# Norms of eight heads at a time, their bound inside VectorE's product, and the copies of turned weights on ScalarE

## The chip, the core and the metric

The kernel runs on one core of a Trainium2 chip. The core has five engines that run their own instruction streams in order and wait for one another through semaphores: TensorE (PE; its weight loads are shown apart as PEld), VectorE (DVE), ScalarE (ACT), GpSimd (POOL) and the engine that issues the DMAs (SP). The metric is the device time of one execution in microseconds.

## What is computed

Four blocks follow one another with residuals: an attention, an FP4 feed-forward, a second attention, and a stack of six layers, each a local attention over windows of 32 tokens and a gated feed-forward. Only the six layers are touched. Per layer and head of width 64, over 2048 tokens of width 128 and 16 heads:

```python
def l2norm(t):
    return t / jnp.maximum(jnp.linalg.norm(t, axis=-1, keepdims=True), 1e-12)
...
q = l2norm(q) * qs
k = l2norm(k) * ksc
q = q * cos * scale + rotate_half(q) * sin * scale
k = k * cos * inv + rotate_half(k) * sin * inv
sim = jnp.einsum('bhwie,bhwje->bhwij', bq, bk2) * QK_SCALE
attn = jax.nn.softmax(jnp.where(mask, -jnp.finfo(sim.dtype).max, sim), -1)
out = jnp.einsum('bhwij,bhwje->bhwie', attn, bv2)
return out @ Wo          # then + x, then the gated feed-forward + x
```

## The kernel before

The first three blocks are a program of their own and stay as they are. The function `layers` holds the six layers: five turns of a loop and the sixth written out. In it each engine has one list of instructions in an order written by hand, and semaphores alone tie the lists together.

A layer has two parts. `attend` goes over NT = 16 tiles of 128 tokens, T = 0 to 15, in a software pipeline: while tile T is scored, the queries (i = 0) and keys (i = 1) of the tiles ahead are projected, normed and rotated, and the weights of tile T-1 are turned and multiplied with the values. `forward` goes over four chunks of 512 tokens, and projects and norms the first queries and keys of the next layer on the way.

For one projection of queries or keys of a tile (1024 columns, two PSUM banks b = 0, 1 of eight heads each) the chain is this:

- PE `project` (line 1264) writes two banks. It may overwrite a bank when `normalise` has read the one before from it.
- ACT `squares` (line 1485) squares each bank.
- DVE `sum_squares` (line 1644) sums them, one reduction for each eight heads.
- ACT `inverse_norms` waits for both sums, then runs three instructions on all 16 heads: a Relu that takes the bound off (line 1491), an Ln that adds it again (1493) and an Exp (1495). Each waits for the one before.
- DVE `normalise` waits for the Exp and multiplies each bank with its heads' inverse norms (line 1655, twice).
- DVE `cosines` (1663) and POOL `rotate` (1201, 1202) multiply with the two tables. They are added on POOL for queries (1208) and on DVE for keys (1671), and PE `turn` (1280) transposes the sum.

For the softmax and the values of a tile: PE `scores` (1298), DVE `maxima` (1677) and `subtract` (1683), ACT `exponentials` (1523), DVE `sums` (1690, 1692), POOL `normalise_weights` (1225). Then PE `turn_weights` (1313) transposes the weights, in two halves f = 0, 1 of four pairs of heads each. Each transposed half is copied from PSUM to `wT` in two pieces, partitions 0 to 63 and 64 to 127. Before the change ACT `place_low` copies the lower piece of both halves (line 1531) and the upper piece of f = 1 (1530), and DVE `place_high` copies the upper piece of f = 0 (1699). PE `values` (1332) waits for the copies of its half; for f = 0 that is both `low` and `high`. ACT `store_o` (1539) and PE `out_project` (1344) end the tile.

The orders written by hand are these, for a tile in mid-layer. PE: turn(T, 0 and 1), out_project(T-2), turn(T, 2 and 3), project keys of T+1, turn_weights(T-1), scores(T), values(T-1), project queries of T+2, project values of T+1. DVE: residual(T-2), sum_squares of T+1's keys, place_high(T-1), normalise T+1's keys, maxima, subtract, sum_squares of T+2's queries, cosines and add_rotated for T+1's keys, sums, normalise and cosines of T+2's queries. ACT: store_qk(T), squares of T+1's keys, place_low(T-1, 0), inverse_norms of T+1's keys, place_low(T-1, 1), store_o(T-1), squares of T+2's queries, exponentials, inverse_norms of T+2's queries, store_values(T+1).

Of the kernel before, what the change touches and what calls it, by code (L numbers as in the profile page):

```python
# [10 lines left out]
ALU = mybir.AluOpType  # L11
ACT = mybir.ActivationFunctionType
AX = mybir.AxisListType

P = 128
N = 2048
NT = N // P
# [4 lines left out]
EPS = 1e-5  # L22
# [1022 lines left out]
WIN = 32  # L1045
LD = 64
LH = 16
HALF = LH // 2
# [7 lines left out]
LN_RANGE = 2.0 ** 24  # L1056
NORM_MIN = 1e-12
START = 1
O_START = 4
# [9 lines left out]
PT_BANK = [7, 5]  # L1069
# [6 lines left out]
def layers(nc, t, a):  # L1076
# [4 lines left out]
    with ExitStack() as ctx:  # L1081
        s = semaphores(ctx, nc, "l_", "w_qkv w_tab w_o w_mlp xs tab a_ready v_ready square total root qn cosine v_done rotated "
                       "t_ready t_free s_ready nmax sub exp_done sums rcp normed p_ready low high earlier_even earlier_odd "
                       "o_ready o_free y_ready added mean centred varied ln_sq rstd xn gate gelu up hidden y log bound clear seen")
        sb = lambda name, shape, dt=F32: ctx.enter_context(nc.sbuf_tensor("l_" + name, shape, dt))
        X, ps = t.X, t.ps
# [11 lines left out]
        norm = sb("norm", [P, 3, LH])  # L1098
# [30 lines left out]
        with nc.Block() as block:  # L1129
# [115 lines left out]
            def _(e):  # L1245
# [71 lines left out]
                def values(l, T, f):  # L1317
# [3 lines left out]
                    if f == 0:  # L1321
                        e.wait_ge(s.high, n + 1)
                    if f == 0:
                        e.wait_ge(earlier[T % 2], START + (l * (NT // 2) + T // 2 + 1) * 32)
# [150 lines left out]
            def _(e):  # L1475
# [12 lines left out]
                def inverse_norms(l, T, i):  # L1488
                    n = (l * NT + T) * 2 + i
                    e.wait_ge(s.total, START + 2 * n + 2)  # L1490
                    e.activation(norm[:, 1, :], norm[:, 0, :], ACT.Relu, bias=const[:, 4:5]).then_inc(s.root, 1)
                    e.wait_ge(s.root, 3 * n + 1)
                    e.activation(norm[:, 1, :], norm[:, 1, :], ACT.Ln, bias=const[:, 0:1], scale=LN_RANGE).then_inc(s.root, 1)
                    e.wait_ge(s.root, 3 * n + 2)
                    e.activation(norm[:, 2, :], norm[:, 1, :], ACT.Exp, bias=const[:, 1:2], scale=-0.5).then_inc(s.root, 1)  # L1495
# [29 lines left out]
                def place_low(l, T, f):  # L1525

                    n = l * NT + T
                    e.wait_ge(s.p_ready, 2 * n + f + 1)
                    if f:
                        e.copy(wT[LD:P, 16:32, 1, :], ps[LD:P, PT_BANK[1], :].rearrange("p (m q) -> p m q", q=WIN))  # L1530
                    e.copy(wT[0:LD, 16 * f:16 * f + 16, 0, :], ps[0:LD, PT_BANK[f], :].rearrange("p (m q) -> p m q", q=WIN))\  # L1531
                        .then_inc(s.low, 1)
# [101 lines left out]
            def _(e):  # L1634
# [11 lines left out]
                def normalise(l, T, i):  # L1646
                    n = (l * NT + T) * 2 + i
                    e.wait_ge(s.root, 3 * n + 3)
# [4 lines left out]
                    for b in range(2):  # L1653
                        heads = slice(HALF * b, HALF * (b + 1))
                        e.tensor_tensor(qn[:, i, heads, :], ps[:, b, :].rearrange("p (h d) -> p h d", h=HALF),  # L1655
                                        norm[:, 2, heads].unsqueeze(2).to_broadcast([P, HALF, LD]), ALU.mult).then_inc(s.qn, 1)
# [37 lines left out]
                def place_high(l, T, f):  # L1694

                    n = l * NT + T
                    e.wait_ge(s.p_ready, 2 * n + f + 1)
                    e.wait_ge(s.o_ready, O_START + 2 * n - 1 + f)
                    e.tensor_copy(wT[LD:P, 16 * f:16 * f + 16, 1, :],
                                  ps[LD:P, PT_BANK[f], :].rearrange("p (m q) -> p m q", q=WIN)).then_inc(s.high, 1)  # L1700

# [15 lines left out]
                def attend(l):  # L1717
                    for T in range(NT):
# [5 lines left out]
                        if T:  # L1724
                            place_high(l, T - 1, 0)
# [16 lines left out]
                    place_high(l, NT - 1, 0)  # L1742
# [74 lines left out]
def tables():  # L1817
# [29 lines left out]
    const = np.zeros((P, 5), np.float32)  # L1847
    const[:, 4] = -NORM_MIN ** 2
    const[:, 0], const[:, 1], const[:, 2] = NORM_MIN ** 2 * LN_RANGE, 0.5 * np.log(LN_RANGE), EPS
# [10 lines left out]
def program(nc, a, out):  # L1860
    with ExitStack() as outer:
# [17 lines left out]
        t.const = t.early[:, SCALES + 4 * LD:SCALES + 4 * LD + 5]  # L1879
# [71 lines left out]
```

## Time and profile before

| | |
|---|---|
| three runs | 3169.4, 3179.58 and 3195.48 us, median 3179.58 us |
| the profiled execution | 3166.38 us, its span 3164.6 us |
| mean granted TensorE clock | 0.968 of full speed |
| the six layers | from about 1340 us of the span to its end |
| a tile of `attend` in mid-layer | 15.47 us |
| a layer, from the first maximum of one to that of the next | about 300 us |

A profile row of a timeline gives the start in the span, the duration (of all instructions that it merges), engine, line, operation, what it writes and reads, and how many instructions it merges. In brackets stands how long the engine stood idle before it and who released it. The engines' pipelines overlap a little, so that a row may start just before the end of the one ahead of it.

### The profile page before, as it was taken

Reading aid. Unit: us, or ns where it says so; the run is one execution under the profiler, and the core shown is the slowest. Engines: PE = TensorE matmul, PEld = TensorE weight load, DVE = VectorE, ACT = ScalarE, POOL = GpSimd, SP = SyncE. Lnnn points to the kernel's source line nnn. Section 1 sums busy time; section 2 is a strip of 40 time slices with the busy share of each in tenths; the row PEclk is TensorE's granted clock in tenths of the full one; section 3 lists DMA queues with packets and bytes.
Section 4 is the critical chain, followed back from the end, with each engine's and each line's share of the span. In section 5 each row is a group of like instructions: output and inputs, shape, how many; then the busy total and the mean of one; then the engine's idle time right before and its main releaser. Section 6 shows DMA issues by size and latency. Waiting matters only on the chain. (4 is left out here: it accounts for less than half of the span.)

```text
span 3164.6 us, 74279 instructions
## 1 busy us (share of the span) xinstructions
PE 2810.0 (89%) x29085; PEld 1575.4 (50%) x29181; DVE 2600.2 (82%) x3866; ACT 2207.2 (70%) x3498; POOL 1358.5 (43%) x818
## 2 busy tenths in 40 slices
PE   3999898998988789779998998998899899998998
PEld 1233333333433333356656664666467657655764
DVE  4999889888788779379968995998699779968995
ACT  2377777677666667668867876887688668867884
POOL 0200433424224210066636663666466546645661
PEclk8699999999999999889999999999999999999999
DMA  3200001010010210011111111111111111111110
GB/s 113 67 2 1 1 8 31 1 38 1 9 32 2 46 42 2 11 35 35 35 49 36 35 35 43 42 35 56 29 35 35 56 29 35 38 46 35 37 39 21
DMA packets 62995, 101.21 MB, mean 32 GB/s; under 512 B 20450, under 2 KB 45216, under 8 KB 61472
## 3 DMA queue, kind: packets, MB, share of 16 engines
q1 hardware_dynamic: 62636, 96.26, 11.2%
q8 instruction: 245, 4.01, 0.5%
q14 instruction: 114, 0.93, 0.1%
HBM read 38.30 MB, written 7.34 MB: 14 GB/s over the span
## 5 line engine op out<-in xcount | busy, mean ns | idle before, releaser
L914 DVE TENSOR_REDUCE a_part<-ps 128x1 f32<-128x512 f32 (+3 forms) x1664 | 985.4, 652 | 155.4 <-PE ps L594 148.5
L890 ACT ACTIVATE a_Pb<-ps 128x1024 f32<-128x1024 f32 (+3 forms) x832 | 762.8, 974 | 348.3 <-PE ps L760 346.9
L1264 PE MATMUL ps<-early 128*128 128x512 f32 x1152 | 563.5, 623 | 89.1 <-DVE l_qn L1655 70.7
L1201 POOL TENSOR_TENSOR l_sine<-l_qn,stack 128x512 f32<-128x512 f32 x192 | 344.2, 1793 | 220.9 <-DVE l_qn L1655 213.6
L1225 POOL TENSOR_TENSOR l_weights<-l_weights,l_rcp 128x1024 f32<-128x1024 f32 x96 | 182.5, 1901 | 495.9 <-DVE l_rcp L1692 495.9
L594 PE MATMUL ps<-stack,a_QS 48*128 48x512 bf16 x1024 | 313.2, 405 | 74.0 <-DMA a_QS<-pieces 32.0
L1264 PEld LDWEIGHTS ps<-early 128*128 128x128 f32 x1152 | 207.7, 194 | 317.1 <-issue 130.5
L1644 DVE TENSOR_REDUCE l_norm<-l_square 128x8 f32<-128x512 f32 x384 | 253.6, 683 | 100.4 <-ACT l_square L1485 92.5
L1485 ACT ACTIVATE l_square<-ps 128x512 f32<-128x512 f32 x384 | 228.0, 596 | 107.1 <-PE ps L1264 102.4
L1655 DVE TENSOR_TENSOR l_qn<-ps,l_norm 128x512 f32<-128x512 f32 x384 | 246.5, 684 | 56.5 <-ACT l_norm L1495 56.1
L1663 DVE TENSOR_TENSOR l_cosine<-l_qn,stack 128x1024 f32<-128x1024 f32 x192 | 286.3, 1491 | 4.1
L644 PE MATMUL ps<-a_Pb,V 128*32 128x256 f32 (+1 forms) x3968 | 280.1, 399 | 0.0
L594 PEld LDWEIGHTS ps<-stack,a_QS 48*128 48x128 bf16 x1024 | 76.0, 94 | 346.7 <-DVE a_part L914 266.3
L1202 POOL TENSOR_TENSOR l_sine<-l_qn,stack 128x512 f32<-128x512 f32 x192 | 243.1, 1266 | 0.0
L1208 POOL TENSOR_TENSOR l_hat<-l_cosine,l_sine 128x1024 f32<-128x1024 f32 x96 | 227.3, 2368 | 22.1 <-POOL l_sine L1202 19.1
L1298 PE MATMUL ps<-l_kT,l_qT 128*64 128x64 f32 x6144 | 221.2, 225 | 14.0
L1280 PE MATMUL ps<-ident,l_hat 128*128 128x128 f32 x1536 | 205.9, 278 | 23.1 <-DVE early L1762 7.5
L493 POOL TENSOR_TENSOR a_xc<-x,a_stat 128x512 f32<-128x512 f32 x12 | 12.5, 1038 | 488.0 <-DVE a_stat L971 488.0
L1298 PEld LDWEIGHTS ps<-l_kT,l_qT 128*64 128x64 f32 x6144 | 194.8, 138 | 54.5 <-issue 54.5
L1280 PEld LDWEIGHTS ps<-ident,l_hat 128*128 128x128 f32 x1536 | 180.6, 143 | 79.2 <-issue 65.4
L1332 PE MATMUL ps<-l_wT,l_V_earlier 128*64 128x64 f32 x3072 | 193.2, 225 | 3.0 <-ACT l_wT L1531 2.4
L1344 PE MATMUL ps<-l_oT,l_w_o 128*128 128x128 f32 x1536 | 188.2, 276 | 4.1 <-ACT l_oT L1539 4.1
(215 smaller groups left out, 5001.5 us busy)
## 6 DMA issues: line engine op xcount, KB each, us to landing
l_V_earlier<-l_V SPq DMA_DIRECT2D x96, 384.0 KB, 3.5
l_V_earlier<-l_V SPq DMA_DIRECT2D x96, 128.0 KB, 3.3
early<-in_L_ffn_Wqkv_dram SPq DMA_DIRECT2D x6, 1536.0 KB, 8.2
a_QS<-pieces SPq DMA_DIRECT2D x96, 64.0 KB
pieces<-a_piece SPq DMA_DIRECT2D x6, 512.0 KB, 2.6
pieces<-early SPq DMA_DIRECT2D x12, 256.0 KB, 2.7
a_KS<-pieces SPq DMA_DIRECT2D x48, 64.0 KB
l_w_o<-in_L_ffn_Wo_dram SPq DMA_DIRECT2D x6, 512.0 KB, 4.0
```

Source lines behind the costliest of these rows:

```text
L594: mm = e.matmul(bank[:, 0:width], QS[rows, c, pair, qt * P:(qt + 1) * P], KS[A][rows, pair, b * CH:b * CH + width], start=not masked, stop ...
L644: mm = e.matmul(O[32 * h:32 * h + 32, lo:hi], V[A][:, kt, at:at + 32], Pb[:, n % 2, h, lo:hi], start=(kt == 0), stop=(kt == tiles_of(u) - ...
L890: e.activation(Pb[:, n % 2, 2 * p:2 * p + 2, lo:CH], ps[:, 2 * p:2 * p + 2, lo:CH], ACT.Exp)\
L914: e.tensor_reduce(part[:, u % 2, column(h, qt), b:b + 1], bank[:, 0:width], AX.X, ALU.max)\
L1201: e.tensor_tensor(sine[:, :, 0:ROT], swap[:, :, ROT:LD], table[:, :, 0:ROT], ALU.mult).then_inc(s.rotated, 1)
L1202: e.tensor_tensor(sine[:, :, ROT:LD], swap[:, :, 0:ROT], table[:, :, ROT:LD], ALU.mult).then_inc(s.rotated, 1)
L1264: e.matmul(ps[:, (V_BANK[T] if i == 2 else 0) + b, :], XS[:, T * P:(T + 1) * P], w_qkv[:, at:at + CH], start=True, stop=True).then_inc(s.v ...
L1280: tr = e.transpose(ps[:, TURN_BANK[r], j * P:(j + 1) * P], hat[:, i, at:at + P], t.ident[:, :])
L1298: mm = e.matmul(ps[half:half + LD, bank, at:at + LD], qT[:, T % 2, j, w, :, :], kT[:, T % 2, j, WIN * w:WIN * (w + 2)], start=False, stop= ...
L1644: e.tensor_reduce(norm[:, 0, heads], square[:, heads, :], AX.X, ALU.add).then_inc(s.total, 1)
L1655: e.tensor_tensor(qn[:, i, heads, :], ps[:, b, :].rearrange("p (h d) -> p h d", h=HALF), norm[:, 2, heads].unsqueeze(2).to_broadcast([P, H ...
L1663: e.tensor_tensor(cosine[:, i, :, :], qn[:, i, :, :], tab[:, 2 * i, T, :].unsqueeze(1).to_broadcast([P, LH, LD]), ALU.mult).then_inc(s.cos ...
```

## The change

Three things are changed in `layers`.

First, `inverse_norms` runs for each eight heads: an Ln and an Exp for bank 0 when its sum is there, then an Ln and an Exp for bank 1. The Relu is gone; four instructions of 128x8 stand where three of 128x16 stood.

Second, `normalise` is a scalar_tensor_tensor for each bank: it takes the smaller of the inverse norm and 1/NORM_MIN and multiplies it with the projection. It waits for the Exp of its own bank. The small number that the Ln adds is lowered to keep the logarithm finite.

Third, `place_high` and its semaphore `high` are gone. ACT `place_low` copies both pieces of both halves, and PE `values` waits for `low` alone.

```diff
                 def inverse_norms(l, T, i):
-                    n = (l * NT + T) * 2 + i
-                    e.wait_ge(s.total, START + 2 * n + 2)
-                    e.activation(norm[:, 1, :], norm[:, 0, :], ACT.Relu, bias=const[:, 4:5]).then_inc(s.root, 1)
-                    e.wait_ge(s.root, 3 * n + 1)
-                    e.activation(norm[:, 1, :], norm[:, 1, :], ACT.Ln, bias=const[:, 0:1], scale=LN_RANGE).then_inc(s.root, 1)
-                    e.wait_ge(s.root, 3 * n + 2)
-                    e.activation(norm[:, 2, :], norm[:, 1, :], ACT.Exp, bias=const[:, 1:2], scale=-0.5).then_inc(s.root, 1)
+                    for b in range(2):
+                        n = ((l * NT + T) * 2 + i) * 2 + b
+                        heads = slice(HALF * b, HALF * (b + 1))
+                        e.wait_ge(s.total, START + n + 1)
+                        e.activation(norm[:, 1, heads], norm[:, 0, heads], ACT.Ln, bias=const[:, 0:1], scale=LN_RANGE).then_inc(s.root, 1)
+                        e.wait_ge(s.root, 2 * n + 1)
+                        e.activation(norm[:, 2, heads], norm[:, 1, heads], ACT.Exp, bias=const[:, 1:2], scale=-0.5).then_inc(s.root, 1)
...
                 def place_low(l, T, f):
...
-                    if f:
-                        e.copy(wT[LD:P, 16:32, 1, :], ps[LD:P, PT_BANK[1], :].rearrange("p (m q) -> p m q", q=WIN))
+                    e.copy(wT[LD:P, 16 * f:16 * f + 16, 1, :], ps[LD:P, PT_BANK[f], :].rearrange("p (m q) -> p m q", q=WIN))
                     e.copy(wT[0:LD, 16 * f:16 * f + 16, 0, :], ps[0:LD, PT_BANK[f], :].rearrange("p (m q) -> p m q", q=WIN))\
                         .then_inc(s.low, 1)
...
                 def normalise(l, T, i):
                     n = (l * NT + T) * 2 + i
-                    e.wait_ge(s.root, 3 * n + 3)
...
                     for b in range(2):
                         heads = slice(HALF * b, HALF * (b + 1))
-                        e.tensor_tensor(qn[:, i, heads, :], ps[:, b, :].rearrange("p (h d) -> p h d", h=HALF),
-                                        norm[:, 2, heads].unsqueeze(2).to_broadcast([P, HALF, LD]), ALU.mult).then_inc(s.qn, 1)
+                        e.wait_ge(s.root, 4 * n + 2 * b + 2)
+                        e.scalar_tensor_tensor(out=qn[:, i, heads, :], in0=norm[:, 2, heads].unsqueeze(2).to_broadcast([P, HALF, LD]),
+                                               scalar=1.0 / NORM_MIN, in1=ps[:, b, :].rearrange("p (h d) -> p h d", h=HALF),
+                                               op0=ALU.min, op1=ALU.mult).then_inc(s.qn, 1)
...
-                def place_high(l, T, f):
-
-                    n = l * NT + T
-                    e.wait_ge(s.p_ready, 2 * n + f + 1)
-                    e.wait_ge(s.o_ready, O_START + 2 * n - 1 + f)
-                    e.tensor_copy(wT[LD:P, 16 * f:16 * f + 16, 1, :],
-                                  ps[LD:P, PT_BANK[f], :].rearrange("p (m q) -> p m q", q=WIN)).then_inc(s.high, 1)
```

The calls of `place_high` in VectorE's `attend` (one for each tile) and the wait for `high` in `values` go with it, and the constant that the Relu took.

On ScalarE, in the loop over the layers, between the squares of tile T+1's keys and the last copy of tile T-1's turned weights, this stands before (l_wT is the copied weights, l_norm the sums and the norms, l_p_ready the signal of the transposes, l_total that of the sums, l_root that of a norm's step):

```order
L1531 COPY l_wT<-ps 64x16x32 [waits l_p_ready]
L1490 REGISTER_ALU
L1491 ACTIVATE l_norm<-l_norm,early 128x16 [waits l_total]
L1492 ISA
L1493 ACTIVATE l_norm<-l_norm,early 128x16 [waits l_root]
L1494 REGISTER_ALU
L1495 ACTIVATE l_norm<-l_norm,early 128x16 [waits l_root]
L1528 REGISTER_ALU
L1530 COPY l_wT<-ps 64x16x32 [waits l_p_ready]
```

and this stands there after:

```order
L1528 COPY l_wT<-ps 64x16x32 [waits l_p_ready]
L1529 COPY l_wT<-ps 64x16x32
L1491 REGISTER_ALU
L1492 ACTIVATE l_norm<-l_norm,early 128x8 [waits l_total]
L1493 ISA
L1494 ACTIVATE l_norm<-l_norm,early 128x8 [waits l_root]
L1491 REGISTER_ALU
L1492 ACTIVATE l_norm<-l_norm,early 128x8 [waits l_total]
L1493 ISA
L1494 ACTIVATE l_norm<-l_norm,early 128x8 [waits l_root]
L1527 REGISTER_ALU
L1528 COPY l_wT<-ps 64x16x32 [waits l_p_ready]
```

One copy more stands ahead of the norms, and two pairs of Ln and Exp, each with its own wait for a sum, stand in the place of Relu, Ln and Exp.

On VectorE, in the same tile, from the sums of tile T+1's keys to their normalised product, this stands before (l_qn is the normalised product, l_rotated GpSimd's signal that the buffer is free):

```order
L1643 ISA
L1644 TENSOR_REDUCE l_norm<-l_square 128x8 [waits l_square]
L1643 REGISTER_ALU
L1644 TENSOR_REDUCE l_norm<-l_square 128x8 [waits l_square]
L1699 COPY l_wT<-ps 64x16x32 [waits l_o_ready,l_p_ready]
L1648 ISA
L1650 ISA [waits l_root]
L1655 TENSOR_TENSOR l_qn<-ps,l_norm 128x512 [waits l_rotated]
L1655 TENSOR_TENSOR l_qn<-ps,l_norm 128x512
```

and this stands there after:

```order
L1641 ISA
L1642 TENSOR_REDUCE l_norm<-l_square 128x8 [waits l_square]
L1641 REGISTER_ALU
L1642 TENSOR_REDUCE l_norm<-l_square 128x8 [waits l_square]
L1647 ISA
L1652 ISA [waits l_rotated]
L1653 SCALAR_TENSOR_TENSOR l_qn<-l_norm,ps 128x512 [waits l_root]
L1652 REGISTER_ALU
L1653 SCALAR_TENSOR_TENSOR l_qn<-l_norm,ps 128x512 [waits l_root]
```

The copy is gone, and each of the two products has a wait for its own norms. TensorE's rows keep their order.

## Rows read from the trace of the kernel before

**Rows 1.** The page: busy time, share of the span and instructions of each engine.

```profile
PE 2810.0 (89%) x29085; PEld 1575.4 (50%) x29181; DVE 2600.2 (82%) x3866; ACT 2207.2 (70%) x3498; POOL 1358.5 (43%) x818
```

**Rows 2.** Timeline of VectorE over one mid-layer tile of the second layer.

```profile
1756.84 1.45 DVE L1644 TENSOR_REDUCE l_norm<-l_square 128x8 f32<-128x512 f32 x2 [0.39 <-ACT l_square L1485]
...
1762.18 1.29 DVE L1655 TENSOR_TENSOR l_qn<-ps,l_norm 128x512 f32<-128x512 f32 x2
1763.50 1.76 DVE L1663 TENSOR_TENSOR l_cosine<-l_qn,stack 128x1024 f32<-128x1024 f32 x1
...
1765.79 1.28 DVE L1644 TENSOR_REDUCE l_norm<-l_square 128x8 f32<-128x512 f32 x2
1767.10 0.69 DVE L1699 COPY l_wT<-ps 64x512 f32<-64x512 f32 x1
1768.24 1.29 DVE L1655 TENSOR_TENSOR l_qn<-ps,l_norm 128x512 f32<-128x512 f32 x2 [0.44 <-ACT l_norm L1495]
...
1772.31 1.46 DVE L1644 TENSOR_REDUCE l_norm<-l_square 128x8 f32<-128x512 f32 x2 [0.39 <-ACT l_square L1485]
```

**Rows 3.** Timeline of TensorE over the same tile.

```profile
1762.92 1.99 PE L1264 MATMUL ps<-early 128*128 128x512 f32 x4 [0.73 <-DVE l_qn L1655]
...
1769.13 0.29 PE L1332 MATMUL ps<-l_wT,l_V 128*64 128x64 f32 x4
1769.34 0.34 PE L1332 MATMUL ps<-l_wT,l_V_earlier 128*64 128x64 f32 x4
...
1770.43 3.70 PE L1264 MATMUL ps<-early 128*128 128x512 f32 x8
```

**Rows 4.** Timeline of ScalarE over the same tile.

```profile
1759.08 0.31 ACT L1495 ACTIVATE l_norm<-l_norm,early 128x16 f32<-128x16 f32 x1
1759.30 0.99 ACT L1499 COPY l_V<-ps 128x1024 f32<-128x1024 f32 x1
...
1765.44 0.57 ACT L1531 COPY l_wT<-ps 64x512 f32<-64x512 f32 x1
1767.11 0.31 ACT L1491 ACTIVATE l_norm<-l_norm,early 128x16 f32<-128x16 f32 x1 [1.10 <-DVE l_norm L1644]
...
1767.79 0.31 ACT L1495 ACTIVATE l_norm<-l_norm,early 128x16 f32<-128x16 f32 x1
...
1768.71 0.58 ACT L1531 COPY l_wT<-ps 64x512 f32<-64x512 f32 x1
...
1771.68 0.60 ACT L1485 ACTIVATE l_square<-ps 128x512 f32<-128x512 f32 x1 [0.55 <-PE ps L1264]
```

**Rows 5.** Groups of instructions by line, the layers: busy us, mean ns | idle before.

```profile
L1655 DVE TENSOR_TENSOR l_qn<-ps,l_norm 128x512 f32<-128x512 f32 x384 | 246.5, 684 | 56.5 <-ACT l_norm L1495 56.1 <-POOL l_sine L1202 0.4
...
L1751 DVE SCALAR_TENSOR_TENSOR l_weights<-ps,l_b,l_gelu 128x512 f32<-128x512 f32 (+1 forms) x72 | 53.8, 747 | 34.4 <-PE ps L1415 21.7 <-ACT l_gelu L1591 12.4
...
L1769 DVE SCALAR_TENSOR_TENSOR l_xn<-l_xn,l_vec,l_cosine 128x512 f32<-128x512 f32 x24 | 18.0, 748 | 14.8 <-ACT l_cosine L1551 14.8
```

**Rows 6.** Timeline, all engines: from one layer's end into the next's first tile.

```profile
1963.79 1.29 DVE L1655 TENSOR_TENSOR l_qn<-ps,l_norm 128x512 f32<-128x512 f32 x2 [1.17 <-ACT l_norm L1495]
...
1967.92 2.82 PE L1280 MATMUL ps<-ident,l_hat 128*128 128x128 f32 x12 [2.01 <-DVE early L1762]
...
1975.03 1.29 DVE L1655 TENSOR_TENSOR l_qn<-ps,l_norm 128x512 f32<-128x512 f32 x2 [1.17 <-ACT l_norm L1495]
```

**Rows 7.** Timeline of GpSimd: a product in the mid-layer tile, one in tile 14.

```profile
1762.28 1.90 POOL L1225 TENSOR_TENSOR l_weights<-l_weights,l_rcp 128x1024 f32<-128x1024 f32 x1 [4.94 <-DVE l_rcp L1692]
...
1895.35 1.26 POOL L1202 TENSOR_TENSOR l_sine<-l_qn,stack 128x512 f32<-128x512 f32 x1
```

**Rows 8.** Timeline at a layer's last tiles: VectorE in tile 14.

```profile
1895.65 2.04 DVE L1663 TENSOR_TENSOR l_cosine<-l_qn,stack 128x1024 f32<-128x1024 f32 x1
```

**Rows 9.** Timeline at a layer's last tile, 15: ScalarE's last copy and TensorE.

```profile
1915.46 0.58 ACT L1531 COPY l_wT<-ps 64x512 f32<-64x512 f32 x1
...
1916.09 0.34 PE L1332 MATMUL ps<-l_wT,l_V_earlier 128*64 128x64 f32 x4
```

More of the change, by code:

```diff
@@ L1057 @@
 NORM_MIN = 1e-12
+LN_FLOOR = NORM_MIN ** 2 * 1e-9
 START = 1
@@ L1082, in layers @@
         s = semaphores(ctx, nc, "l_", "w_qkv w_tab w_o w_mlp xs tab a_ready v_ready square total root qn cosine v_done rotated "
-                       "t_ready t_free s_ready nmax sub exp_done sums rcp normed p_ready low high earlier_even earlier_odd "
+                       "t_ready t_free s_ready nmax sub exp_done sums rcp normed p_ready low earlier_even earlier_odd "
                        "o_ready o_free y_ready added mean centred varied ln_sq rstd xn gate gelu up hidden y log bound clear seen")
@@ L1321, in values @@
                     if f == 0:
-                        e.wait_ge(s.high, n + 1)
-                    if f == 0:
                         e.wait_ge(earlier[T % 2], START + (l * (NT // 2) + T // 2 + 1) * 32)
@@ L1723, in attend @@
                             sum_squares(l, T + 1, 1)
-                        if T:
-                            place_high(l, T - 1, 0)
                         if ahead:
@@ L1741, in attend @@
                     centre(l, 1)
-                    place_high(l, NT - 1, 0)
                     centre(l, 2)
@@ L1846, in tables @@
     mask_c = np.stack([np.tile(low(seen), (1, 8)), np.tile(np.concatenate([low(seen0), low(seen)], 1), (1, 4))], 1)
-    const = np.zeros((P, 5), np.float32)
-    const[:, 4] = -NORM_MIN ** 2
-    const[:, 0], const[:, 1], const[:, 2] = NORM_MIN ** 2 * LN_RANGE, 0.5 * np.log(LN_RANGE), EPS
+    const = np.zeros((P, 4), np.float32)
+    const[:, 0], const[:, 1], const[:, 2] = LN_FLOOR * LN_RANGE, 0.5 * np.log(LN_RANGE), EPS
     const[:, 3] = growth[i % LD] ** (CH // (WIN // 2))
@@ L1878, in program @@
         t.scales = t.early[:, SCALES:SCALES + 4 * LD].rearrange("p (i d) -> p i d", i=4)
-        t.const = t.early[:, SCALES + 4 * LD:SCALES + 4 * LD + 5]
+        t.const = t.early[:, SCALES + 4 * LD:SCALES + 4 * LD + 4]
         t.ps = outer.enter_context(nc.psum_tensor("ps", [P, 8, CH], F32))
```

## The prediction

> **What bounds the kernel now.** I read the page first, for the busy shares, then the timelines of one mid-layer tile engine by engine, then those of a layer's ends, and the groups by line for the price of each operation. The page shows TensorE at 89% and VectorE at 82% of the span [rows 1], which names no bound. The timelines do. In a mid-layer tile of 15.47 us three waits form a ring. TensorE's key projection waits 0.73 us for VectorE's normalised queries and starts at 1762.92. From there TensorE runs without a gap worth naming through turned weights, scores and values to the next query projection at 1770.43 [rows 3]. ScalarE, idle for 0.55 us, squares that projection from 1771.68 for 0.60 us, to 1772.28 [rows 4]. VectorE, idle for 0.39 us, starts to sum the squares at 1772.31 [rows 2]. One tile earlier the same sum starts at 1756.84, and from it VectorE works without a wait to the normalised queries at 1762.18 [rows 2], whose first half lets TensorE go at 1762.92. So the ring is VectorE 1756.84 to 1762.9 (6.1 us), TensorE to about 1771.6 (8.7), ScalarE to 1772.3 (0.7): 15.5 us, the whole tile.
>
> What the reader is to see: the rest of VectorE's list, from the second product of the queries at 1762.8 to the subtraction's end near 1771.9, is not on this ring. It holds the copy that the change removes (0.69 us at 1767.10) and the wait for ScalarE's norms (0.44 us before 1768.24) [rows 2]. The 0.39 us at its end are slack. The norms themselves touch the ring at one place. They hold up ScalarE's last copy of turned weights, which runs from 1768.71 for 0.58 us, to 1769.29 [rows 4]. TensorE's second half of the values starts at 1769.34, though the first half's last group stands at 1769.13 and such groups follow one another every 0.12 us or so [rows 3]. That is a wait of about 0.1 us.
>
> **The change part by part, in a mid-layer tile.**
>
> *Off VectorE, the copy.* 0.69 us go, and a copy of about 0.58 us [rows 4] joins ScalarE ahead of the norms. ScalarE's first copy starts at 1765.44, so the two are done by about 1766.6; it then stood idle until 1767.11, 1.10 us in all [rows 4], and this idle time hides the second copy.
>
> *The norms by eight heads.* VectorE's two sums take 1.28 us from 1765.79 [rows 2]; the first is there at about 1766.45. ScalarE is free at about 1766.6. Relu starts at 1767.11 and Exp at 1767.79, two steps of 0.34 us, and Exp runs 0.31 us [rows 4]. So Ln and Exp for bank 0 end near 1767.25, and for bank 1, whose sum comes at 1767.07, near 1767.8. Today all norms are there at 1768.10. VectorE starts bank 0 at about 1767.3 in place of 1768.24 and ends bank 1 at about 1768.7 in place of 1769.53: 0.8 us earlier. It arrives 0.8 us sooner at the sum of squares, for which it waits anyway: 0.39 us of idle time become about 1.1 us. Worth nothing on the ring.
>
> *What does reach the ring.* ScalarE's last copies end near 1769.0 instead of 1769.29, before TensorE wants them: **-0.10 us** a tile.
>
> *The product with the bound.* No such form on these operands is in the trace. The nearest rows: the tensor_tensor that it replaces, 684 ns; a scalar_tensor_tensor of the same size with one operand in PSUM, as here, 747 ns; one with both in SBUF, 748 ns [rows 5]. Bounds 0 and +64 ns; I take +63, by the row with PSUM. On the ring stands only the first of the queries' two products: **+0.06 us** a tile. The second costs nothing: the cosines behind it end at 1765.26 whenever they start before, since they end 1.08 us after GpSimd's product over the weights, which ends at 1764.18 [rows 2, 7].
>
> *Four norms for three behind the exponentials.* Two instructions that don't depend on one another start 0.22 us apart (Exp at 1759.08, the next copy at 1759.30), dependent ones 0.34 [rows 4]. The queries' norms thus take 0.22 us more, and the copies of queries and keys behind them shift by that. The end of that run is the square of the keys' first bank. The second bank's square waits for TensorE and doesn't move. Hidden; if that cover were gone, 0.2 us a tile.
>
> So a tile gains 0.04 us; 12 tiles in 6 layers: **-2.9 us**. Bounds: -0.10 if the new form costs nothing, +0.2 if ScalarE's extra work is not covered.
>
> **At the layers' ends the norms are on the path.** VectorE waits 1.17 us for them before the last product of a layer's feed-forward part. That product delays the residual sum, for which TensorE then waits 2.01 us at 1967.92. In the next layer's first tile it waits 1.17 us again, at 1975.03 [rows 6]. With halves, bank 0's norms come at about the time when the second sum ends, by the steps above, and the wait shrinks to 0.1 or 0.2 us with a short one between the products: 0.9 us each. On the path are two of these for five passages between layers, and three at the start (the first layer's first queries and keys, and its first tile): 13 x 0.9 = **-11.7 us**. Check: all such waits add up to 56.1 us [rows 5], of which about 84 tiles x 0.44 are 37; the 19 left hold 13 x 1.1 = 14.
>
> **At the last tile the copy is on the path.** In tile 15 ScalarE's last copy ends at 1916.04 and TensorE starts on it at 1916.09 [rows 9]; nothing else is left to do. One copy more comes ahead of it: +0.6 us. Removing the copy from VectorE gives nothing back there. In tile 14 VectorE has no squares to wait for, so the 0.8 us from above would run through to the turned weights. But its cosines, which start at 1895.65 and last 2.04 us [rows 8], end 1.08 us after GpSimd's second sine product, which runs from 1895.35 for 1.26 us [rows 7]. They queue behind it. Started 0.8 us earlier they go first, the sine product goes behind them, and the sum of both is due when it was. I count -0.1. Together 6 x 0.5 = **+3.0 us**.
>
> The Trainium skill (SBUF — State Buffer, section Who interferes with whom) says that a VectorE instruction with two SBUF inputs contends with a GpSimd instruction that reads SBUF, and that the loser blocks. Both places agree, with the 1.08 us. Without that rule the 0.8 us in tile 14 would count in full and the sum would be lower by 4 us.
>
> **Sum:** -2.9 - 11.7 + 3.0 = -11.6 us, against the profiled execution's 3166.38: 3154.8. That execution lies 13 us under the median of the three runs, 3179.58, which spread over 26 us. The forecast for a median is 3179.58 - 11.6 = **3168 us**, -0.4%.
>
> **Rivals.**
>
> *VectorE is the bound after all (faster).* For it: it is busy for all but 1.0 us of a tile. Then copy and most of the wait for norms come off each tile, 0.69 + 0.25, less four dearer products, 0.25: 0.7 us x 84 = -59, with the ends -68: 3112 us. Against it: its 0.39 us wait for the square, every tile [rows 2], which an engine that sets the pace hasn't.
>
> *ScalarE comes late with the turned weights (slower).* If bank 0's norms gain nothing and the four instructions run one after another from 1767.11, 4 x 0.34, the last copies end at about 1769.65. TensorE's values wait 0.4 us instead of 0.1: +0.3 x 84 = +25, with the rest +18: 3197 us, still inside 1%. It decides for over 1% from 1769.8 on. Against it: bank 0's sum is signalled on its own.
>
> *The new product is slow (slower).* Were it to take a second pass, twice the tensor_tensor's 684, its first half adds 0.6 to 0.7 us to the ring in each tile: +55, less the 9 elsewhere: 3226 us. Against it: the rows at 747 and 748 [rows 5]. The Trainium skill (Vector Engine (DVE) Microarchitecture Reference, Points that are easy to get wrong) says that a scalar_tensor_tensor with two SBUF sources other than bf16 halves throughput. The row with two f32 sources in SBUF shows 748 ns against 747 with one, so this trace doesn't bear it out.
>
> *The change does nothing:* the waits at the ends turn into others; 3180 us, within 1%.
>
> **How the numbers follow.** About 1% (32 us) is what a measurement of this kernel can tell from no change. My forecast with its neighbours, nothing and a mildly late ScalarE: 0.82. VectorE the bound: 0.10, faster. ScalarE late by 0.5 us or more: 0.05, the slow product: 0.03, both slower. The range goes from 3168 less 21 to 3168 plus 25: the tile's bounds (-0.10 and +0.2 in 84 tiles, -5 and +20 beside the forecast) and half of the runs' spread.
>
> **What would show it.** Right: VectorE's copy rows gone; its wait before the sums of the queries' squares at about 1.1 us in place of 0.39; its wait before the keys' product halved; the tile at 15.4 us; products at about 747 ns; the 1.17 us waits at the layers' ends nearly gone; TensorE without a wait at the second half of the values, and 0.6 us later at it in tile 15. Wrong: a tile under 15.2 us, or one over 15.7 with TensorE waiting for ScalarE's copies or VectorE's products over 0.8 us.

## The result, and the profile after

The changed kernel takes 3160.95 us (median of 20 runs), the kernel before, on the same chip, 3174.39 us: a ratio of 0.9951, 95% interval 0.9938 to 0.9963 (the ratio is not the quotient of the two medians, which is 0.9958; one run of the kernel before, at 5089.85 us, is outside it as slow). That is 0.5% less, inside the 1% that I called no change, and the forecast of 3168 us was 7 us too high. In a second set of runs on another chip the ratio was 0.9964 (0.9946 to 0.9982).

The profiled execution of after has the longer span, 3167.4 us against 3164.6. The part ahead of the layers, which the change leaves alone, made that difference: it ended (at ScalarE's first instruction of the layers) at 1360.31 us in place of 1340.03, at a mean granted clock of 0.93 in place of 0.95 over its first 1337 us. In 14 profiled executions of all kernels here the layers start anywhere from 1340.0 to 1365.5 us. So I read the layers alone from the traces: from their start to the end of the span before took 1824.6 us and after 1807.1.

The page of after, busy time of each engine [rows 1]:

```profile
PE 2821.0 (89%) x29085; PEld 1573.6 (50%) x29181; DVE 2532.0 (80%) x3770; ACT 2292.2 (72%) x3786; POOL 1363.8 (43%) x818
```

VectorE lost 68 us, ScalarE gained 85. The timeline of one mid-layer tile of the second layer, first VectorE [rows 2]:

```profile
1795.39 1.28 DVE L1642 TENSOR_REDUCE l_norm<-l_square 128x8 f32<-128x512 f32 x2
1796.89 1.29 DVE L1653 SCALAR_TENSOR_TENSOR l_qn<-l_norm,ps 128x512 f32<-128x512 f32 x2 [0.22 <-ACT l_norm L1494]
...
1801.76 1.45 DVE L1642 TENSOR_REDUCE l_norm<-l_square 128x8 f32<-128x512 f32 x2 [1.16 <-ACT l_square L1484]
```

The copy is gone, the wait ahead of the keys' product fell from 0.44 to 0.22 us, and what VectorE gained became wait for the queries' squares: 1.16 us in place of 0.39. ScalarE's rows of the same tile, then TensorE's [rows 3, 4]:

```profile
1795.16 0.58 ACT L1528 COPY l_wT<-ps 64x512 f32<-64x512 f32 x1
1795.75 0.58 ACT L1529 COPY l_wT<-ps 64x512 f32<-64x512 f32 x1
1796.23 0.30 ACT L1492 ACTIVATE l_norm<-l_norm,early 128x8 f32<-128x8 f32 x1
1796.56 0.30 ACT L1494 ACTIVATE l_norm<-l_norm,early 128x8 f32<-128x8 f32 x1
1796.77 0.28 ACT L1492 ACTIVATE l_norm<-l_norm,early 128x8 f32<-128x8 f32 x1
1797.09 0.30 ACT L1494 ACTIVATE l_norm<-l_norm,early 128x8 f32<-128x8 f32 x1
1797.41 0.58 ACT L1528 COPY l_wT<-ps 64x512 f32<-64x512 f32 x1
1798.00 0.58 ACT L1529 COPY l_wT<-ps 64x512 f32<-64x512 f32 x1
```

TensorE:

```profile
1792.51 1.99 PE L1265 MATMUL ps<-early 128*128 128x512 f32 x4 [0.67 <-DVE l_qn L1653]
...
1798.72 0.29 PE L1331 MATMUL ps<-l_wT,l_V 128*64 128x64 f32 x4
1798.84 0.29 PE L1331 MATMUL ps<-l_wT,l_V_earlier 128*64 128x64 f32 x4
...
1799.87 3.70 PE L1265 MATMUL ps<-early 128*128 128x512 f32 x8
```

ScalarE runs without a gap from the copies through four norms to the last copies, which end at 1798.58, before TensorE wants them. The second half of the values follows the first after 0.12 us, as any group does. From the keys' to the queries' projection TensorE takes 7.36 us, before 7.51. The tile is 15.32 us long, before 15.47.

The groups by line, busy us and mean ns of one | idle before [rows 5]:

```profile
L1653 DVE SCALAR_TENSOR_TENSOR l_qn<-l_norm,ps 128x512 f32<-128x512 f32 x384 | 246.2, 681 | 27.5 <-ACT l_norm L1494 24.0 <-issue 1.7
```

The product with the bound takes 681 ns; the plain one took 684. The waits for norms fell from 56.1 to 24.0 us. At a layer's end [rows 6]:

```profile
1976.42 1.28 DVE L1642 TENSOR_REDUCE l_norm<-l_square 128x8 f32<-128x512 f32 x2 [0.75 <-ACT l_square L1484]
...
1977.80 1.29 DVE L1653 SCALAR_TENSOR_TENSOR l_qn<-l_norm,ps 128x512 f32<-128x512 f32 x2
...
1981.93 2.82 PE L1281 MATMUL ps<-ident,l_hat 128*128 128x128 f32 x12 [1.23 <-DVE early L1750]
```

The product follows the sums at once, and TensorE's wait for the residual is 1.23 us in place of 2.01. In tile 15 the last values start 3.11 us after the turned weights, 0.59 us later than before (1916.09 - 1913.57 = 2.52) [rows 9]:

```profile
1928.04 1.09 PE L1314 MATMUL ps<-ident,l_weights 128*128 128x128 f32 x8 [0.87 <-POOL l_weights L1226]
...
1931.15 0.34 PE L1331 MATMUL ps<-l_wT,l_V_earlier 128*64 128x64 f32 x4
```

By the starts of VectorE's maxima, one for each tile, the 17.5 us divide as follows:

| stretch | before | after | difference | my steps |
|---|---|---|---|---|
| layers' start to the first tile's maximum | 35.08 | 32.38 | -2.7 | -2.7 |
| first layer, tile 0 to 2 | 31.83 | 30.89 | -0.9 | 0 |
| six layers, tile 2 to 14 | 1113.71 | 1102.76 | -10.9 | -2.9 |
| five passages, tile 14 to the next layer's tile 2 | 570.03 | 564.23 | -5.8 | -6.5 |
| sixth layer, tile 14 to the end | 73.92 | 76.83 | +2.9 | +0.5 |
| sum | | | -17.5 | -11.6 |

The maximum itself moved inside the tile: without the copy (0.69 us) and with 0.22 us less wait ahead of it, it comes 0.9 us earlier after a tile's start. That takes 0.9 us from the second row and puts 0.7 us into the last, where the sixth layer's tiles are a little shorter; the passages hold both of its sides.

The tail of a layer, its tiles 14 and 15, shows something that I had not foreseen. Tile 14 of the second layer in the timeline of VectorE, GpSimd and TensorE [rows 7, 8], first rows of before:

```profile
1889.74 1.15 PE L1298 MATMUL ps<-l_kT,l_qT 128*64 128x64 f32 x32
...
1894.13 1.25 POOL L1201 TENSOR_TENSOR l_sine<-l_qn,stack 128x512 f32<-128x512 f32 x1
...
1895.79 1.99 PE L1264 MATMUL ps<-early 128*128 128x512 f32 x4 [1.47 <-DVE l_weights L1683]
...
1897.83 1.22 DVE L1671 TENSOR_TENSOR l_hat<-l_cosine,l_sine 128x1024 f32<-128x1024 f32 x1
...
1902.58 1.09 PE L1313 MATMUL ps<-ident,l_weights 128*128 128x128 f32 x8 [1.28 <-POOL l_weights L1225]
```

and the same of after:

```profile
1902.73 1.15 PE L1299 MATMUL ps<-l_kT,l_qT 128*64 128x64 f32 x32
...
1907.13 1.27 POOL L1202 TENSOR_TENSOR l_sine<-l_qn,stack 128x512 f32<-128x512 f32 x1
...
1907.73 1.75 DVE L1662 TENSOR_TENSOR l_cosine<-l_qn,stack 128x1024 f32<-128x1024 f32 x1
...
1907.87 1.99 PE L1265 MATMUL ps<-early 128*128 128x512 f32 x4 [0.72 <-DVE l_weights L1682]
...
1908.34 2.28 POOL L1203 TENSOR_TENSOR l_sine<-l_qn,stack 128x512 f32<-128x512 f32 x1
...
1910.84 1.23 DVE L1670 TENSOR_TENSOR l_hat<-l_cosine,l_sine 128x1024 f32<-128x1024 f32 x1 [1.35 <-PE ps L1281]
...
1915.59 1.24 PE L1314 MATMUL ps<-ident,l_weights 128*128 128x128 f32 x8 [2.20 <-POOL l_weights L1226]
...
1917.19 1.98 PE L1299 MATMUL ps<-l_kT,l_qT 128*64 128x64 f32 x32 [0.36 <-issue]
```

Cosines and sines have changed places, and the sum behind them (L1670) starts 3.71 us after GpSimd's first sine product; before it was 3.70. (The row names TensorE as the releaser; but the sum starts 0.22 us after GpSimd's second sine product ends at 1910.62, and where only the norms are changed, by 0.22 us too, before that group of TensorE has ended.) TensorE reaches the turned weights 12.86 us after tile 14's scores, before 12.84. So nothing is late there. But TensorE's wait, which was 1.47 us ahead of the values' projection and 1.28 ahead of the turned weights, is now 0.72 and 2.20. Behind it the scores take 1.98 us in place of 1.15. The view of stretches tells why, here in the fourth layer. Its columns are the length, the busy time of PE, PEld, DVE, ACT and POOL, and last the granted clock, the DMAs' share and GB/s. Tile 14 and the passage to the next layer, before:

```profile
2501.00:2507.00 6.00, 5.17 (x137) 4.57 (x135) 3.14 (x3) 2.97 (x6) 0.00 (x0) 1.00 0.64 236
2563.00:2571.00 8.00, 5.74 (x19) 4.05 (x20) 2.71 (x4) 5.53 (x9) 5.78 (x3) 0.60 0.02 5
```

and after:

```profile
2511.00:2516.00 5.00, 4.64 (x106) 4.01 (x107) 0.92 (x1) 1.74 (x3) 0.00 (x0) 0.73 0.51 174
2573.00:2581.00 8.00, 5.26 (x54) 3.48 (x54) 3.34 (x5) 6.04 (x10) 5.79 (x3) 1.00 0.02 6
```

TensorE's rows behind the wait for the residual in the two passages:

```profile
2565.91 2.82 PE L1280 MATMUL ps<-ident,l_hat 128*128 128x128 f32 x12 [1.87 <-DVE early L1762]
...
2576.11 1.09 PE L1281 MATMUL ps<-ident,l_hat 128*128 128x128 f32 x8 [0.95 <-DVE early L1750]
```

Before, TensorE's clock stayed at 2.4 GHz in tile 14 and went to 1.2 GHz in the passage, during the 1.87 us wait for the residual there (0.77 over the three us to 2566, 0.50 over the five behind). After, that wait is 0.95 us, the passage runs at the full clock, and tile 14 doesn't. In the first two layers of after, the clock falls in tile 14 and in the passage.

### The profile page after: what moved, and what is told of

Its sections match the earlier page's. It is cut to its first block and busy times, and to the rows that moved or that the text cites. A ratio compares the mean times of both kernels' runs of the same rounds, so it can differ in the third digit from the quotient of the medians.

```text
span 3167.4 us, 74725 instructions
## 1 busy us (share of the span) xinstructions
PE 2821.0 (89%) x29085; PEld 1573.6 (50%) x29181; DVE 2532.0 (80%) x3770; ACT 2292.2 (72%) x3786; POOL 1363.8 (43%) x818
## 5 line engine op out<-in xcount | busy, mean ns | idle before, releaser
L1653 DVE SCALAR_TENSOR_TENSOR l_qn<-l_norm,ps 128x512 f32<-128x512 f32 x384 | 246.2, 681 | 27.5 <-ACT l_norm L1494 24.0
L1331 PE MATMUL ps<-l_wT,l_V_earlier 128*64 128x64 f32 x3072 | 185.2, 222 | 5.2 <-ACT l_wT L1529 4.9
```

The lines of the kernel that those rows point to most:

```text
L1653: e.scalar_tensor_tensor(out=qn[:, i, heads, :], in0=norm[:, 2, heads].unsqueeze(2).to_broadcast([P, HALF, LD]), scalar=1.0 / NORM_MIN, in ...
```

## The experiments

Each kernel's times stand beside runs of the kernel before on the same chip; the last two columns are read from the trace: the layers from the first tile's maximum to the end, and how long TensorE's clock was granted at 1.2 GHz in them (up to 10 us before the end).

| kernel | median us | before | ratio, 95% interval | layers us | at 1.2 GHz us |
|---|---|---|---|---|---|
| before | | | 1 | 1789.5 | 30.7 |
| the change | 3160.95 | 3174.39 | 0.9951 [0.9938, 0.9963] | 1774.7 | 30.7 |
| copies alone (e1) | 3178.35 | 3178.43 | 0.9998 [0.9984, 1.0013] | 1793.8 | 27.3 |
| norms alone (e2) | 3146.16 | 3178.43 | 0.9894 [0.9857, 0.9931] | 1763.3 | 13.7 |
| change, sums first (e3) | 3144.79 | 3178.43 | 0.9883 [0.9843, 0.9923] | 1765.0 | 27.3 |
| change, plain product (e5) | 3153.75 | 3178.43 | 0.9926 [0.9901, 0.9950] | 1775.2 | 30.7 |
| before, sums first (e4) | 3174.08 | 3175.75 | 0.9989 [0.9973, 1.0006] | 1791.9 | 37.5 |
| e3, last copy on VectorE (e6) | 3138.04 | 3175.75 | 0.9879 [0.9858, 0.9899] | 1754.4 | 17.1 |
| norms alone, sums first (e7) | 3139.29 | 3175.75 | 0.9890 [0.9872, 0.9909] | 1752.8 | 17.1 |
| change, tile 14's copy back (e8) | 3158.93 | 3175.75 | 0.9951 [0.9933, 0.9969] | 1766.8 | 13.7 |
| the change again (c1) | 3158.52 | 3172.15 | 0.9964 [0.9946, 0.9982] | 1778.0 | 37.5 |
| as e8 (c2) | 3151.57 | 3172.15 | 0.9945 [0.9922, 0.9968] | 1771.6 | 20.5 |
| as e2 (c3) | 3142.62 | 3172.15 | 0.9910 [0.9883, 0.9937] | 1763.1 | 13.7 |
| as e7 (c4) | 3136.37 | 3172.15 | 0.9896 [0.9870, 0.9922] | 1752.8 | 17.1 |

Before and the change have the low clock for equally long, so its length doesn't explain the 14.8 us between their layers. Between the change and the norms alone the lengths differ.

**The copies alone.** The kernel before, with `place_high` gone and this in ScalarE's `place_low`:

```diff
-                    if f:
-                        e.copy(wT[LD:P, 16:32, 1, :], ...)
+                    e.copy(wT[LD:P, 16 * f:16 * f + 16, 1, :], ...)
```

> The kernel before, with one part of the change: ScalarE makes all copies of the turned weights, VectorE none. Norms and products are as before. Theory A (the tile is a ring of VectorE, TensorE and ScalarE, on which the copy does not lie): ScalarE's second copy fills idle time ahead of the norms, whose sums come as before; its last copies end where they did; the tile stays at 15.47 us. In tile 15 one more copy of 0.6 us stands on the path, 6 times: 3 to 4 us slower than before, ratio 1.001. Rival B (what the change gives comes from taking work off VectorE): the tile falls to 15.3 us here, 84 x 0.15 = 13 us, ratio 0.996.

The tile stays at 15.475 us, and VectorE's timeline in it shows where the 0.69 us went:

```profile
1791.76 1.28 DVE L1641 TENSOR_REDUCE l_norm<-l_square 128x8 f32<-128x512 f32 x2
1794.20 1.29 DVE L1652 TENSOR_TENSOR l_qn<-ps,l_norm 128x512 f32<-128x512 f32 x2 [1.17 <-ACT l_norm L1493]
...
1798.28 1.46 DVE L1641 TENSOR_REDUCE l_norm<-l_square 128x8 f32<-128x512 f32 x2 [0.40 <-ACT l_square L1483]
```

The wait for the norms grew from 0.44 to 1.17 us; the wait for the squares is what it was. The copy stood in time in which VectorE waits anyway. The rival by which VectorE is the bound falls. The layers are 4.3 us longer, where 3 to 4 were expected for tile 15's copy; the times show no difference.

**The norms alone.** The change without its third part; VectorE keeps the sixteen copies of a layer.

> The change without its part on the copies: norms for each eight heads and the product with the bound, while VectorE still copies the upper piece of the first half. Theory A: the tile is as short as with the whole change, 15.3 us, since the norms come early enough for ScalarE's last copies; VectorE's wait before the sums of the queries' squares is 0.7 to 0.9 us, between 0.39 (before) and 1.16 (the change); the waits for norms at the layers' starts shrink as in the change; tile 15 is without the extra copy. Ratio to before 0.994, a little under the whole change. Rival B: the tile stays at 15.47 us and only the starts gain, ratio 0.997.

The tile is 15.32 us, as with the whole change, so all of the ring's gain comes from the norms. VectorE waits 0.65 us for the queries' squares, a little under the 0.7 to 0.9 expected. On the time the expectation missed: not 0.994 but 0.9894, and the norms alone beat the whole change, by 11.4 us of its layers. The scores in tile 14 keep their 1.15 us in all six layers, tile 15 keeps its three copies, and the clock is low for 17.1 us less.

**The plain product.** The change with the tensor_tensor of before, the bound left out:

```diff
-                        e.scalar_tensor_tensor(out=qn[:, i, heads, :], in0=norm..., scalar=1.0 / NORM_MIN, in1=ps..., op0=ALU.min, op1=ALU.mult)
+                        e.tensor_tensor(qn[:, i, heads, :], ps..., norm..., ALU.mult)
```

> The whole change, but the normalised product is a tensor_tensor of projection and inverse norm for each bank, as before the change, each with its own wait; the bound on the inverse norm is left out of the computation. Theory A: the scalar_tensor_tensor costs what the tensor_tensor does (681 ns here, 684 before), so the tile stays at 15.32 us and the time at that of the change, ratio 0.995. Rival D (the new form costs something that the durations do not show): the tile falls by 0.05 us or more, 84 x 0.05 = 4 us, ratio 0.994 or less.

```profile
L1653 DVE TENSOR_TENSOR l_qn<-ps,l_norm 128x512 f32<-128x512 f32 x380 | 244.0, 683 | 27.7 <-ACT l_norm L1494 24.4 <-issue 1.7
```

683 ns against 681, the same tile of 15.32 us, layers within 0.5 us: the bound is free here. The ratio of 0.9926 is where rival D put it, but its interval overlaps that of the change, and the tile didn't shorten by the 0.05 us that this rival asks for. The clock fell in tile 14 of four layers in this execution, not of six.

**The sums first.** The change, with another order in VectorE's list for tile 14 alone, so that the weights needn't wait for the sum of cosines and sines:

```diff
+                        if T == NT - 2:
+                            sums(l, T)
                         if ahead:
                             add_rotated(l, T + 1)
-                        sums(l, T)
+                        if T != NT - 2:
+                            sums(l, T)
```

> The whole change, and in tile 14 of each layer VectorE sums the softmax weights ahead of the addition of the rotated keys instead of behind it. Theory A: in the changed kernel GpSimd's product over tile 14's weights comes late, TensorE stands idle for 2.20 us, and the granted clock falls after that, so that the first half of tile 15's scores takes 1.98 us instead of 1.15. With the sums first the wait falls under 0.5 us, the clock stays up, and the interval from tile 14's maxima to tile 15's falls from 15.55 to about 12 us: 6 x 3.6 = 21 us faster than the change, ratio to before 0.988. Rival C (the scores of tile 15 are slow because the weights of the next part are loaded by DMA in that stretch, at 285 GB/s): the wait goes, but the scores still take 1.98 us: 6 x 2.2 = 13 us, ratio 0.991.

TensorE's wait falls from 2.20 to 0.65 us and the scores take 1.15 us in every layer, though the DMAs move as much as in the change's tile 14. First a stretch of the change's tile 14 in the second layer; then, with the sums first, one layer's tile 14, a stretch behind its tile 15 and one in the next layer's first tile:

```profile
1915.00:1920.00 5.00, 4.05 (x51) 3.24 (x54) 0.00 (x0) 2.32 (x4) 0.46 (x1) 0.66 0.78 285
...
2194.00:2200.00 6.00, 5.20 (x120) 4.50 (x120) 1.25 (x2) 3.75 (x8) 1.08 (x1) 1.00 0.85 295
2207.00:2212.00 5.00, 4.17 (x68) 3.67 (x67) 0.00 (x0) 4.26 (x8) 5.00 (x4) 0.66 0.01 3
2273.00:2284.00 11.00, 9.11 (x103) 5.93 (x103) 8.49 (x12) 8.78 (x19) 7.69 (x4) 0.84 0.38 98
```

The load of the DMAs is not what slows the scores. But the low clock is not gone: it now comes behind tile 15 (9.5 us after that tile's maximum) in four layers and in the first tile of the next in three of them, where tile 0 to 2 takes 30.9 us in place of 29.2. The layers gain 9.7 us, of the 21 expected.

**One copy back.** The change, with only the copy that stands in tile 14's list on VectorE again:

```diff
                             sum_squares(l, T + 1, 1)
+                        if T == NT - 2:
+                            place_high(l, T - 1, 0)
```

> The change, with one of the sixteen copies of a layer given back to VectorE: the one that stands in tile 14's list, ahead of the keys' product. Theory A: what cost the tail its 2.4 us a layer was that VectorE came 0.7 us earlier there and set its cosines ahead of GpSimd's sine product, so that the sum and then the weights came later and TensorE stood 2.20 us instead of 1.28, after which its clock was granted at half. The copy holds VectorE up by 0.69 us: TensorE's wait ahead of tile 14's turned weights back at about 1.7 us, the clock whole, tile 14 to tile 15 from 15.57 to about 13.55 us, 6 x 2.0 = -12 us against the change, about 3149 us. Rival (the clock in tile 14 fell for another reason that the change brings, such as ScalarE's part): 15.5 us stays, about 3161 us.

```profile
1911.83 1.09 PE L1314 MATMUL ps<-ident,l_weights 128*128 128x128 f32 x8 [1.66 <-POOL l_weights L1226]
1913.06 1.15 PE L1299 MATMUL ps<-l_kT,l_qT 128*64 128x64 f32 x32
```

(TensorE's wait and ScalarE's copies for that one half were changed to match.) Tile 14 to 15 takes 13.55 us in every looped layer, as expected, and its clock is whole. The gain is 7.9 us of the layers, not 12: 0.5 us of the 2.0 are only VectorE's maximum in tile 14 coming later by the copy (tile 2 to 14 is 0.5 us longer). In the weights' being late, this expectation is wrong: they are due when they were.

**Other orders and copies.** The kernel before with sums first (e4); the sums first in the change, with tile 15's copy back on VectorE (e6: `place_high(l, NT - 1, 0)` behind `centre(l, 1)`); the norms alone with sums first (e7).

> The kernel before with the other order in tile 14 alone. Theory A: TensorE's wait there goes from 1.28 to about 0.6 us, tile 14 to tile 15 from 13.16 to about 12.5 us, 6 x 0.65 = -4 us against the kernel before. Rival M, the stretch of low clock moves to where it is dearer: 12.5 us in tile 14 too, but the rest of the layer longer by as much, no difference to the kernel before.

> The change with tile 14's other order, and in tile 15 VectorE copies the upper piece of the first half again, as before the change. Theory A: on the tail's path stands one copy of ScalarE less: TensorE starts its last values 0.6 us sooner after tile 15's first turned weights, 6 x 0.6 = -3.6 us against the other order alone, about 3141 us. Rival: the copy in tile 15 is hidden behind something else, the last values start when they did, 3145 us.

> The norms' part of the change alone (VectorE keeps its copies), and in tile 14 the sums of the exponentials ahead of the sum of cosines and sines. Theory A, idle time alone: tile 14 to tile 15 from 13.55 to about 12.5 us, as with the whole change, 6 x 1.0 = -6 us against the norms alone, about 3140 us. Rival M, the stretch of low clock only moves: it comes at tile 15 plus 9.5 us and at the next layer's first tile, each about +1.7 us in the layers that were free of it, and the time is 3146 us or above.

In e4 the rival holds. Tile 14 to 15 takes 12.76 us in place of 13.16, but tile 0 to 2 is 31.5 to 31.8 us in all layers, where before it was 30.1 in the later ones; the layers are 2.4 us longer, and the times tell no difference. In e6 the last values start 2.52 us after tile 15's turned weights again, 0.59 sooner than in e3, so the 0.6 us are on the path; the layers gain 10.6 us, of which 6 times 0.59 is that copy; 3.4 more stand in the first tiles, of which two fewer fell to the low clock, and 3.7 between tile 15 and the next layer, where in e6 the clock didn't fall right behind tile 15, though it did later, in four of the five passages. In e7 TensorE's wait in tile 14 is 0.22 us and tile 14 to 15 takes 12.11 us; the layers are 10.5 us shorter than with the norms alone, where 6 were expected:

```profile
1886.41 1.09 PE L1314 MATMUL ps<-ident,l_weights 128*128 128x128 f32 x8 [0.22 <-POOL l_weights L1226]
1887.64 1.15 PE L1299 MATMUL ps<-l_kT,l_qT 128*64 128x64 f32 x32
```

**Four side by side**, five rounds on one chip: the change, one copy back, the norms alone, and those with sums first.

> The change itself once more, beside the three that follow and on the same chip. In the traces its layers, from the first maximum to the end, took 14.8 us less than those of the kernel before. If that is what the time shows: ratio to the kernel before 0.995, and tile 14's turned weights again behind a wait of 2.2 us of TensorE. If the stretches of low clock lie elsewhere from one execution to the next, the tail shows 13.6 in some layers and 15.6 us in others.

> Tile 14's copy back on VectorE, beside the change on the same chip. In the trace its layers took 7.9 us less than those of the change. Theory A (the tail's longer wait and the low clock behind it cost that): 0.25% less time than the change, ratio to the kernel before 0.9925. Rival (in executions that aren't profiled the clock falls elsewhere, and nothing is gained): as the change, 0.995.

> The norms' part alone, beside the change on the same chip. In the traces its layers took 11.4 us less than those of the change. Theory A: 0.36% less time than the change, ratio to the kernel before 0.9915 or less, so the copies' part costs as much. Rival (the copies' part costs nothing, as beside the old norms): as the change, 0.995.

> The norms' part alone with the sums first in tile 14, beside the change on the same chip. In the traces its layers took 10.5 us less than those of the norms alone and 22 us less than those of the change. Theory A: 0.7% less time than the change, 0.33% less than the norms alone, ratio to the kernel before 0.988. Rival (the low clock moves, and the order is worth nothing): as the norms alone.

The medians go down in that order: 3158.5, 3151.6, 3142.6 and 3136.4 us. The intervals of the change and of the norms alone don't overlap; those of neighbours do, so that one copy back, and the sums first on top of the norms, are borne out by the traces but not by the times alone. One copy back, at 0.9945, stands nearer its rival's 0.995 than the 0.9925 expected: tile 14 keeps its clock in all six layers, but in four of them the clock fell behind tile 15. The norms alone came out as expected; with the sums first the ratio is 0.9896, where 0.988 was expected. The norms alone and their version with sums first repeat tile for tile (layers 1763.3 and 1763.1, 1752.8 twice). The change doesn't: in this execution the clock fell in tile 14 of three layers only, and behind tile 15 of four. Two layers of it, turned weights and scores, then the two stretches:

```profile
1605.52 1.09 PE L1314 MATMUL ps<-ident,l_weights 128*128 128x128 f32 x8 [2.17 <-POOL l_weights L1226]
1606.75 1.15 PE L1299 MATMUL ps<-l_kT,l_qT 128*64 128x64 f32 x32
...
1903.85 1.09 PE L1314 MATMUL ps<-ident,l_weights 128*128 128x128 f32 x8 [2.18 <-POOL l_weights L1226]
1905.09 1.79 PE L1299 MATMUL ps<-l_kT,l_qT 128*64 128x64 f32 x32
```

```profile
1603.00:1609.00 6.00, 3.68 (x73) 2.98 (x73) 0.80 (x4) 3.52 (x7) 1.90 (x1) 1.00 0.85 296
1902.00:1908.00 6.00, 4.00 (x53) 3.28 (x56) 0.19 (x1) 2.87 (x6) 1.72 (x1) 0.78 0.75 278
```

The same wait and the same work, once at the full clock and once not. In the looped layers, where the clock stays, tile 14 to 15 takes 14.07 us, where it falls 15.56: 1.5 us is the price of a fall. All that the tail's interval has over the norms' 13.55 beside it is the 0.5 us of the maximum's place.

## Why the prediction was right, and where its terms were off

- **The forecast:** 5.2 of its 7 us too much are the kernel before, whose median is 3174.39 us over 20 runs where I had 3179.58 over three. The gain is 13.4 us by the medians and 17.5 by the layers of one trace each, where I had 11.6.
- **The ring, and the copy off it:** right. The rows of after and the copies alone show both: VectorE's gain is wait.
- **The queries' four norms, hidden:** right. Nothing on the ring grew by the 0.2 us that it would cost without its cover; TensorE's wait for the normalised queries is 0.67 us, before 0.73.
- **What reaches the ring, -0.10 us:** right in place, too small. TensorE's second half of values starts 0.09 us sooner against the first (0.94 us in place of 1.03), and its own length fell from 1.09 to 1.03. A stop cost 0.06 us more than the wait that I read between the rows. Together -0.15.
- **The product, +0.06 us:** mis-sized. I took the row at 747 ns because it has an operand in PSUM; the form takes 681. It was the lower bound that I had kept.
- **So the tile** gained 0.155 us, not 0.04, and the stretch from tile 2 to 14 gained 10.9 us where I had 2.9. Five looped layers give back 0.33 us each to a stop of VectorE ahead of a queries' product between the maxima of tiles 3 and 4, which the profile puts down to issue (1.7 us in the row of the product); they gained 1.54 us each. The sixth layer, which is written out, gained 3.2: its tile fell from 15.43 to 15.16 us, since TensorE's wait for the last copies, 0.1 us in the loop, had been 0.22 there.
- **13 waits of 0.9 us:** right where it can be read. The start shows -2.7 us, as worked out. Of VectorE's waits for norms, 19 were over 0.9 us before, 21.2 us in all; after, one is. What the ten in the passages brought can't be told from the clock there.
- **The last copy, +0.6 us:** right, 0.59.
- **Tile 14, the places changed:** right, to 0.01 us. The cosines take 1.75 us and the second sine product 2.28 where it took 1.26, and the sum is due when it was. That is the rule of the Trainium skill (SBUF — State Buffer, section Who interferes with whom) on VectorE and GpSimd blocking one another, and the trace agrees.
- **The tail as a whole:** a term was missing. With the last copy, nothing more should have come there than +0.5 us a layer. Instead TensorE's two waits became one short and one long, and its clock fell behind the long one, in six layers of the first execution and three of the other, at 1.5 us each. Some of that replaces a fall that the kernel before has in the passage, which is why the five passages come out only 0.7 us from my sum. That is luck: the clock was low for 27.3 us of them before and for 23.9 after, at other places, and my sum has no term for it.
- **The range:** its bounds don't follow from the terms that I named for them (-5 - 13 = -18 and +20 + 13 = +33, not -21 and +25). In the rival of late ScalarE, +25 with the ends' -8.7 is +16.3, not +18. Neither touches the result.

The two errors have opposite signs and partly cancel: the tiles brought 8 us more than forecast, the last tail took 2.4 more, of which 1.6 are the clock's fall in tile 14 (15.35 us, where the plain product's sixth layer without a fall took 13.79) and 0.7 only the maximum's place. That the class came out right doesn't rest on this: no row had spoken for the large rivals. What the prediction missed is that a part of the change that is worth nothing on the ring isn't free. Beside the new norms the copies' part costs 11.4 us of the layers in one pair of executions and 14.9 in the other: 3.5 for tile 15's copy and 1.3 between tiles 2 and 14, where the stops are. The other 6.6 and 10.1 us go with 17.1 and 23.9 us more of the low clock, some of it in tile 14 and some elsewhere. One such place is tile 15: with the copy there TensorE waits 0.82 us ahead of its last values, without it 0.40, and behind these the clock fell in 12 of the 42 tails of the seven kernels with the copy and in none of the 42 without.

What decides whether the clock falls in tile 14 is open. It fell behind a wait of 1.9 to 2.2 us in 13 of 18 tails (six of the first execution, four of the plain product, three of c1), and in none of the 24 with 1.4 to 1.7 us (e2, e8 and their repeats). The falls in tile 14 thus went with the longer waits, but the wait alone doesn't settle it. Which of the earlier work matters was not taken apart.

The version with the shortest layers, in both of its executions, is the norms for eight heads with VectorE's copies kept and the sums first in tile 14: 0.9890 [0.9872, 0.9909] and 0.9896 [0.9870, 0.9922]. By the times alone it can't be told from e6, at 0.9879 [0.9858, 0.9899].

## What to carry to other kernels

Taking work off an engine that waits anyway gains nothing, and it may cost: the engine's earlier arrival moves other engines' waits, and two short waits of TensorE can become a long one, behind which its clock falls. Read the waits of TensorE on both sides of a change, sum them by place, and look at the granted clock behind each one that grew. When a change has independent parts, time each alone: here one half was worth more than the whole.

## What was not expected of the hardware

- The scalar_tensor_tensor with a broadcast operand in SBUF and one in PSUM took 681 ns where the other two forms of that size took 747 and 748 [rows 5]; those take their scalar by a pointer and have other operations and strides, and what makes the difference was not tried.
- A stop of TensorE of 0.1 us ahead of the second half of the values went with a half 0.06 us longer (1.09 us in place of 1.03).
- TensorE's granted clock fell to 1.2 GHz behind a wait of 2.2 us in most tails and not in all, with the same work around it; in two of the three layers of c1 where it didn't, it fell behind tile 15, and so it did in two of the three where it had fallen already.
